# A graph network kernel: a GpSimd drain behind every fourth slot of gathers

### What is the reference?

```python
def mlp(h, W, b, gamma, beta):            # batch norm over all rows, then SiLU
    h = h @ W + b
    h = (h - mean(h, 0)) * rsqrt(var(h, 0) + 1e-5) * gamma + beta
    return h * sigmoid(h)

msg = mlp(concat([x[src], edge_attr], 1), W1, b1, g1, be1)        # 400000 x 64
agg = segment_sum(msg, dst) / maximum(count(dst), 1)
x   = layernorm(x + mlp(concat([x, agg], 1), W2, b2, g2, be2))
msg = relu(x[src] + edge_attr)
agg = segment_sum(msg, dst)
x   = layernorm(x + relu(((1 + eps) * x + agg) @ W3.T + b3))
```

### What was edited?

GpSimd gets one more instruction, a drain, behind the gathers of every fourth slot (slots 3, 7, 11, ...), in both stages. That is 156 drains in each stage of 625 slots. Nothing else differs.

```diff
@@ -372,6 +372,8 @@
                                 out=Z[:, r, j, 0:D], out_offset=None, in_=x,
                                 in_offset=bass.IndirectOffsetOnAxis(ap=src_idx[:, n:n + 1], axis=0)
                             ).then_inc(gathered[r], 16)
+                        if g % 4 == 3:
+                            pool.drain()
 
                 @block.tensor
                 def _(pe):
```

### Where does the old version spend its time?

The page is one execution under the profiler, slowest core; times in us unless marked ns, Lnnn a source line. Parts: engine busy times, 40 slices in busy tenths (PEclk is TensorE's granted clock), DMA queues, the critical chain, the costliest instruction groups (busy, mean ns, idle before and its releaser), DMA issues. The chain is left out here.

```text
span 10073.4 us, 84087 instructions
## 1 busy us (share of the span) xinstructions
PE 4515.8 (45%) x22658; PEld 2800.1 (28%) x22658; DVE 1862.2 (18%) x4868; ACT 1235.6 (12%) x2056; POOL 5961.1 (59%) x6272
## 2 busy tenths in 40 slices
PE   3343434343434334337984444444444444444445
PEld 1222222222222222225872222222222222222222
DVE  2111111111111111116763000000000000000002
ACT  0000000000000000004664000000000000000001
POOL 6666666666666666661003666666666666666663
PEclk7666666666666666668995666666666666656666
DMA  3222222222222222224551211112111111211121
GB/s 80 66 67 66 70 67 67 67 68 67 67 66 69 67 66 69 67 67 127 170 155 50 46 46 46 45 45 46 46 46 45 45 46 46 46 45 45 45 46 34
DMA packets 800215, 638.45 MB, mean 63 GB/s; under 512 B 532451, under 2 KB 618703, under 8 KB 799368
## 3 DMA queue, kind: packets, MB, share of 16 engines
q1 hardware_dynamic: 553308, 326.50, 12.1%
q0 software_dynamic: 200416, 208.55, 10.8%
q10 hardware_dynamic: 46400, 102.52, 3.1%
HBM read 528.15 MB, written 108.90 MB: 63 GB/s over the span
## 5 line engine op out<-in xcount | busy, mean ns | idle before, releaser
L371 POOL DMA_INDIRECT Z<-in_x_dram,src_idx x3125 | 2967.8, 950 | 1610.1 <-issue 892.3
L1198 POOL DMA_INDIRECT X<-x_scratch,src_idx x3125 | 2963.1, 948 | 1614.6 <-issue 909.1
L416 PE MATMUL PS<-ZT,W_sb 128*64 128x320 f32 x2500 | 1180.2, 613 | 2742.0 <-ACT ZT L456 2450.5
L1220 PE MATMUL PS<-hot_c,msg_c 128*64 128x48 f32 x6250 | 815.0, 251 | 1955.2 <-issue 1952.5
L1220 PEld LDWEIGHTS PS<-hot_c,msg_c 128*64 128x64 f32 x6250 | 641.4, 167 | 2372.2 <-issue 2278.7
L416 PEld LDWEIGHTS PS<-ZT,W_sb 128*64 128x64 f32 x2500 | 391.6, 183 | 3174.1 <-issue 2430.2
L522 DVE BATCH_NORM_STATS2 stats<-PS 128x320 f32 (+1 forms) x624 | 279.4, 490 | 3673.2 <-remote 3409.2
L456 ACT ACTIVATE ZT<-PS 128x640 f32<-128x640 f32 x625 | 424.8, 702 | 4153.9 <-remote 3394.0
L1257 DVE TENSOR_TENSOR table<-table,PS 64x48 f32 x625 | 130.2, 208 | 4019.8 <-DMA shares_scratch<-counts 2774.2
L1209 PE MATMUL PS<-E,ident 128*128 128x320 f32 x1250 | 685.1, 618 | 313.2 <-issue 300.2
L1240 ACT ACTIVATE msg_c<-PS 128x320 f32<-128x320 f32 x625 | 257.1, 437 | 4274.0 <-DMA counts_scratch<-table 2506.5
(11 more groups left out here) (135 smaller groups left out, 2489.5 us busy)
## 6 DMA issues: line engine op xcount, KB each, us to landing
Z<-in_edge_attr_dram SPq DMA_DIRECT2D x625, 160.0 KB
E<-in_edge_attr_dram SPq DMA_DIRECT2D x625, 160.0 KB
h_scratch<-h_ring ACTq DMA_DIRECT2D x312, 320.0 KB
hT<-h_scratch SPq DMA_DIRECT2D x312, 320.0 KB
Z<-in_x_dram,src_idx POOLq DMA_INDIRECT x3125
X<-x_scratch,src_idx POOLq DMA_INDIRECT x3125
x_nodes<-in_x_dram SPq DMA_DIRECT2D x1, 3125.0 KB
x_ring<-in_x_dram SPq DMA_DIRECT2D x25, 125.0 KB
```

Source lines behind the costliest of these rows:

```text
L371: nc.gpsimd.indirect_dma_start(out=Z[:, r, j, 0:D], out_offset=None, in_=x, in_offset=bass.IndirectOffsetOnAxis(ap=src_idx[:, n:n + 1], ax ...
L416: nc.tensor.matmul(PS[ab * D:(ab + 1) * D, bank + c, 0:HC], W1_sb[:, :], ZT[:, s % 2, c * HC:(c + 1) * HC], start=True, stop=True)
L1198: nc.gpsimd.indirect_dma_start(out=X[:, r, j, :], out_offset=None, in_=x1_dram, in_offset=bass.IndirectOffsetOnAxis(ap=src_idx[:, n:n + 1] ...
L1220: last = nc.tensor.matmul(PS[D:P, SUMS + s % SUMS, 0:WIN], msg[:, s % RING, j, :], hot[:, s % RING, j, :], start=(j == 0), stop=(j == TG - 1))
```

### What were the times without the change?

| what | value |
|---|---|
| time, median of 3 runs | 10068.97 us (10063.32 to 10072.76) |
| profiled execution | 10075.17 us, span 10073.4 us |
| GpSimd busy | 5961.1 us (59%) |
| TensorE matmul busy | 4515.8 us (45%) |
| VectorE busy, ScalarE busy | 1862.2 us (18%), 1235.6 us (12%) |
| gathers of the first stage (line 371) | 3,125, mean 950 ns, started from 29.4 to 4586.9 us |
| gathers of the second stage (line 1198) | 3,125, mean 948 ns, started from 5430.4 to 9933.6 us |

### What happened to the run time?

About level: a run takes 0.39% more time than it did.

The changed kernel takes 10109.04 us (median of 8 runs, 10097.69 to 10115.9) against 10069.75 us (8 runs) of the kernel before on the same chip: a ratio of 1.0039, with a 95% interval of 1.0028 to 1.005. The drains cost 39 us, 0.13 us for each of the 312.

The account below looks back on a forecast made before the run. GpSimd was taken to set the pace in both gather stages, with 1,327 us of ring waits. Drains costing 94 us would mostly vanish in these, leaving the time about where it was: 10,060 us, range 9,450 to 10,165 us.

Parts of the forecast that it names:

- the price of a drain: Both gather stages: each of 312 added drains costs as much as a gap between gathers, 0.30 us, 94 us in all.
- that the stops come anyway at the slots where the drains stand: Both gather stages: GpSimd stops about every fourth slot for its ring of ten slots, at the boundaries that get the drains.
- 349 waits of 3.8 us: GpSimd's ring waits in both stages: 349 of about 3.8 us, 1,327 us in all, taken as stops.
- most of it vanishes in the stops: GpSimd's ring waits: arriving 0.3 us later, it waits 0.3 us less, leaving about 10,060 us; within 0.2% had chance 0.36.
- The risk that was named: At the 349 stops: a drain is itself a shorter catch-up silence; at 2 us some 600 us go; faster had chance 0.37.
- The way to a slower kernel that was named: At the stops: release comes a fixed time after GpSimd falls silent, nothing absorbed, 10,069 + 94 = 10,163 us; slower had chance 0.27.

### Why was the prediction wrong?

**The main cause of the outcome.** A drain behind issued gathers forces GpSimd to stop for about 3.1 us, from the end of one gather to the start of the next, where a plain gap is 0.31 us. 312 of them are 870 us more. The kernel gave 831 us of that back, because GpSimd had to stop anyway: while it gathers without a break the other engines fall behind until its ring of ten slots is full, and they make up much of it in its stops. In the first stage of the kernel before, 296 of ScalarE's 625 copies start in the stops, which are 15% of the time from the first gather to the last; GpSimd is 10 slots ahead of these copies when a stop begins and 8.2 when it ends. Before, 298 such stops (gaps of over 0.6 us) took 1,319 us; with the drains 312 forced stops took 1,204 us, and 53 others 182 us, 1,385 us in all. That is 66 us more standing, less 67 plain gaps of 0.31 us that became stops: 46 us in the two stages by the profiles, and the measured time rose by 39 us.

**The step that failed: the price of a drain.** The prediction said that the trace had no drain to price and took one plain gap, 0.30 us, 94 us in all. A drained stop measured 3.1 us, 2.8 us over a plain gap: the price was out by a factor of nine. It was also wrong that there was nothing to read. The kernel before has drains of GpSimd at the borders of its stages, and one of them stands right behind the gathers of the first stage. Its record and that of the gathers (kernel before, instructions by line: ns min/median/max, first and last start in us):

```profile
L351 POOLq DRAIN  x1: 10047/10047/10047, 4581.6 to 4581.6; - x1
```

```profile
L371 POOL DMA_INDIRECT Z<-in_x_dram,src_idx x3125: 941/944/4180, 29.4 to 4586.9; - x196
```

The drain ends at 4581.6 + 10.0 = 4591.6 us. The last gather ends at 4586.9 + 0.9 = 4587.8 us. So the drain lasted until 3.8 us after the gathers: that is the order of the price, and it stood in the profile. The drain behind the gathers of the second stage (line 1173, 17.7 us long) ends 3.8 us after the last of them too. The drains whose records are short (34 to 157 ns, from 4633.7 us on at the same border) come when the last gather is 46 us past. The Trainium skill, in "VectorE: DVE Perf Modes", section "The DRAIN you can't avoid", knows a drain that is boilerplate at the start and end of a kernel, of about 12 ns on every engine. No drain behind gathers in the changed kernel is near that: 6.5 to 26.5 us by their records.

**The second step that failed: that the stops come anyway at the slots where the drains stand.** The prediction put all drains at slot boundaries where GpSimd stops in any case. In the kernel before it stopped at 29 and 36 of these 156 boundaries of each stage. In the first stage only the beat was the same, every four slots, and the stops moved to the drains; the second stopped every five or six slots by itself, and there the drains added stops. The prediction's count was off as well: of its 349 waits of 3.8 us some were plain gaps, and the stops were 298 of 4.4 us on average.

**Right: most of it vanishes in the stops.** The prediction expected that a GpSimd which arrives later waits less, and that nothing would be absorbed if the release came a fixed time after GpSimd falls silent. In the first stage the release does come so: ScalarE's first copy in a stop starts 3.69 us (median) after the last gather's end without drains and 3.67 us with them. And yet the drains were absorbed, because the drain lies inside that silence and does not put off its beginning: a drained stop is 4.45 us at the median, as long as the undrained one before. By the profiles that stage grew by 10.6 us; with drains in the first stage alone the kernel was 18 us slower (8 to 27 us). In all 831 of 870 us were absorbed.

**The risk that was named came true in half.** The prediction said that a drain might itself be the silence in which the others catch up, with a shorter stop than before, and then some 600 us would go. The first part is so. In the second stage a drained stop is 3.41 us on average (3.18 us at the median) where a stop took 4.58 us on average before, and with the drains the stops for the ring mostly vanish. But shorter stops came more often, 201 in place of 138, so that their sum rose from 631 to 682 us: that stage stopped every five or six slots by itself, and the drains make it stop every four. By the profiles it grew by 36.2 us.

**What the runs showed of the trade.** With the drain behind every third slot in place of every fourth, 416 drains, the kernel took 10004.7 us against 10015.97 us without any (0.9981 to 1.0): the stops for the ring were gone but for five, and the 421 stops came to 1,297 us, nearly the 1,319 us of the 298 stops without drains, which were counted on another chip. With the drain behind every second slot it took 10354.62 us: now the forced stops alone, 312 in each stage, came to 1,746 us, no other stop was left to take away, and TensorE waited for the gathers. With no drain but a wait for the slot's own landing behind every fourth slot, a silence of 2.8 us in the first stage and 2.3 us in the second, it took 10030.48 us against 10015.97 us, with a like exchange of stops. And with a wait that keeps the sequencer's queue of issued gathers as short as the drain behind every second slot leaves it (at most 4 when a slot begins), but without silence, it took 10088.63 us against 10079.19 us, and stops like those of the kernel before were back, 306 of 1,340 us. So the exchange needs GpSimd to stop; it needs neither the drain itself nor a short queue. In every one of these kernels but the one with a drain behind every second slot the stops come to about 600 to 700 us in a stage.

**The range was wide for the same reason.** 10,109 us lies in 9,450 to 10,165 us, but the range was that wide because the price of the one thing added was not known. The way to a slower kernel that was named, nothing is absorbed and 94 us are lost, had the right side for a wrong reason: 39 us came about as a price nine times as high, of which all but a twentieth was absorbed. That this lies within the range is luck. The 9 us by which the forecast of 10,060 us lay under the kernel before belong to no term of its sum.

**What stays open.** Why the others stand while GpSimd gathers. It isn't the length of the sequencer's queue, and the gathers of TensorE's next slot have long landed: in the first stage of the kernel before GpSimd is seven slots ahead of TensorE's transposes at the median. Gathering without a break isn't the whole of it: with the drain behind every third slot ScalarE stayed far behind in the first stage (10.8 us at the median) and followed at once in the second (0.12 us), with nearly the same stops of GpSimd. And a rival is not ruled out: if the other engines need some 4,500 us for a stage however GpSimd's stops lie, the stops of any kernel whose forced ones don't exceed it come to the same sum. That ScalarE's copies bunch in the stops speaks against a steady pace of theirs, but no run changed the others' work.

### What carries over to other kernels?

Before pricing a new instruction, look for the same instruction elsewhere in the trace, also where the engine isn't counted as busy: here a drain behind gathers stood at the end of each stage. Where an engine stops anyway, to let others catch up, a forced stop costs only the difference of two sums, (number x length) after less before, and both factors move: shorter stops that come more often may be no gain. Read an engine that issues ahead by the start-to-start spacing of its work, not by the length of a record that waits for a queue.

### What was not expected of the hardware?

- A drain on GpSimd lasts until the gathers that its sequencer has issued are worked off, up to 12 of them, and 2.3 us more. The Trainium skill, in "Perfetto Trace Analysis", section "GPSIMD Engine Instruction", advises to time GpSimd's instructions by the start-to-start spacing and not by the reported duration. A drain's record is one of the sequencer and not of the engine, but the trace shows the same of it: the drains' records have medians of 12.0 and 17.3 us, and the spacing of the gathers shows a stop of 3.1 us.
- The stop was shorter where less was queued: at the median 3.18 us in the second stage with the drain behind every fourth slot (12 gathers issued and not started when the drain begins, at the median), 2.98 us behind every third (9), 2.76 us behind every second (6).
- While GpSimd gathers back to back, signals from TensorE come late: in the kernel before ScalarE starts 9.1 us (median) after the end of the transposes that it copies, an end that the profile models, and with GpSimd silent after every tenth gather 0.04 us. Not every signal is late: from the end of ScalarE's copy to TensorE's multiplication of it the median is 0.13 us in the kernel before. The 3.7 us from GpSimd's last gather to the release of everything in the first stage is the same with a drain in it (3009.62 to 3013.28 us in one stop) and without (3016.46 to 3020.15 us).
